# One wait per ring slot in the first norm's statistics of a graph-network kernel

**Profile.** The page is one execution under the profiler, slowest core; times in us unless marked ns, Lnnn a source line. Parts: engine busy times, 40 slices in busy tenths (PEclk is TensorE's granted clock), DMA queues, the critical chain, the costliest instruction groups (busy, mean ns, idle before and its releaser), DMA issues.

```text
span 1117.8 us, 12792 instructions
## 1 busy us (share of the span) xinstructions
PE 826.1 (74%) x3789; PEld 645.7 (58%) x3789; DVE 641.6 (57%) x1725; ACT 331.7 (30%) x801; POOL 585.3 (52%) x515
## 2 busy tenths in 40 slices
PE   1288897889878888998487586677881177799990
PEld 0165675666656566776366475566661155677770
DVE  3177756576656566663045353344447977888880
ACT  0234554555445544675222122122220000000000
POOL 6666544555355545410377778777760000077774
PEclk9766878878887887999799898899886578999995
DMA  8646767667676768646447657657556555455641
GB/s 254 203 144 211 241 200 237 208 216 218 205 218 198 227 195 247 193 154 221 161 159 275 210 203 240 230 203 267 197 189 225 209 192 172 118 169 170 195 145 60
DMA packets 111585, 222.93 MB, mean 199 GB/s; under 512 B 28443, under 2 KB 85996, under 8 KB 100510
## 3 DMA queue, kind: packets, MB, share of 16 engines
q1 hardware_dynamic: 62014, 144.86, 39.9%
q0 software_dynamic: 23520, 51.56, 14.8%
q10 hardware_dynamic: 25984, 25.69, 6.6%
HBM read 132.11 MB, written 102.66 MB: 210 GB/s over the span
## 4 chain that ended last, share of the span: by engine, by line
PE 41%; POOL 16%; DMA 15%; DVE 13%; issue 11%; ACT 1%; SPq 0%; DVEq 0%; POOLq 0%; ACTq 0%
PE bank L864 35%; POOL ringA L403 7%; DMA store<-h,slot_gather 5%; POOL store L403 5%; DMA ringA<-in_x,src_gather 5%; DVE small L846 3%; PE bank L957 2%; DMA flags<-cont 2%; PE bank L927 2%; DVE ringA L826 1%; POOL ringC L403 1%; DVE store L835 1%; DMA q<-ringC 1%; PE bank L1029 1%; POOL out_x L447 1%
## 5 line engine op out<-in xcount | busy, mean ns | idle before, releaser
L864 PE MATMUL bank<-Wkv_sb,small 128*128 128x256 f32 x784 | 202.9, 406 | 0.0
L447 POOL DMA_INDIRECT out_x<-store,out_scatter x98 | 98.7, 1008 | 176.4 <-DVE store L835 153.5
L864 PEld LDWEIGHTS bank<-Wkv_sb,small 128*128 128x128 f32 x784 | 154.0, 207 | 19.7 <-issue 0.2
L403 POOL DMA_INDIRECT ringC<-in_x,dst_gather x98 | 92.6, 945 | 125.5 <-DVE ringB L632 109.4
L736 DVE TENSOR_TENSOR work<-bank,ringA 128x256 f32<-128x256 f32 x98 | 41.4, 423 | 189.7 <-PE bank L864 189.5
L403 POOL DMA_INDIRECT ringA<-q,last_gather x98 | 104.7, 1068 | 81.6 <-DMA q<-ringC 52.0
L403 POOL DMA_INDIRECT store<-h,slot_gather x98 | 120.8, 1233 | 29.8 <-issue 29.8
L403 POOL DMA_INDIRECT ringA<-in_x,src_gather x84 | 82.2, 979 | 99.0 <-ACT store L524 91.3
L864 PE MATMUL bank<-W_sb,small 128*128 128x256 f32 x392 | 128.9, 462 | 0.0
L864 PE MATMUL bank<-Wo_sb,small 128*128 128x256 f32 x392 | 109.2, 402 | 26.5 <-DVE store L835 24.5
L864 PE MATMUL bank<-Wq_sb,small 128*128 128x256 f32 x392 | 116.2, 424 | 3.9 <-ACT ringC L478 3.9
(11 more groups left out here) (145 smaller groups left out, 1445.1 us busy)
## 6 DMA issues: line engine op xcount, KB each, us to landing
bulk<-in_x SPq DMA_DIRECT2D x34, 1152.0 KB, 6.7
out_x<-bulk SPq DMA_DIRECT2D x34, 1152.0 KB, 5.3
ringB<-x SPq DMA_DIRECT2D x14, 896.0 KB, 5.9
ringC<-in_x SPq DMA_DIRECT2D x7, 1152.0 KB, 5.7
out_x<-ringC SPq DMA_DIRECT2D x7, 1152.0 KB, 6.9
x<-ringB SPq DMA_DIRECT2D x14, 512.0 KB, 3.7
h<-ringB ACTq DMA_DIRECT2D x14, 512.0 KB, 8.0
q<-ringC ACTq DMA_DIRECT2D x14, 512.0 KB, 9.0
```

Of the source, the lines that this page charges most:

```text
L403: pool.indirect_dma_start(to, None, table, bass.IndirectOffsetOnAxis(ap=at, axis=0), **more).then_inc(landed, 16)
L447: pool.indirect_dma_start(out, bass.IndirectOffsetOnAxis(ap=out_i[:, t:t + 1], axis=0), store[:, t * D:(t + 1) * D], None, bounds_check=N ...
L864: return nc.tensor.matmul(o, lhsT, rhs, start=start, stop=stop)
```

**Starting point.**

- median of 3 runs: 1119.32 us (1116.95 to 1125.88)
- the profiled execution: 1119.58 us, its span 1117.8 us
- mean granted clock of TensorE: 0.855
- busy: PE, PEld: 826.1 us (74%), 645.7 us (58%)
- busy: DVE, ACT, POOL: 641.6 us (57%), 331.7 us (30%), 585.3 us (52%)
- DMA: 222.93 MB, mean 199 GB/s

**Task.**

```python
h = jnp.maximum(_layernorm(x, axis=-1), 0.0)
x = x + _L0_gnn_ref(h, L0_gnn_weight, src, dst, edge_weight)      # relu(segment_sum(w * (h @ W)[src], dst))
h = jnp.maximum(_layernorm(x, axis=-1), 0.0)
x = x + _L1_gnn_ref(h, edge_attr_64, src, dst, Wq, Wk, Wv, W1, b1, W2, b2, Wo, bo)
...
score = jnp.einsum('ehd,ehd->eh', Q[dst], K[src]) / np.sqrt(HD)
score = score + jax.nn.relu(efeat @ W1 + b1) @ W2 + b2
m = jax.ops.segment_max(score, dst, num_segments=n)
ex = jnp.exp(score - m[dst])
alpha = ex / jax.ops.segment_sum(ex, dst, num_segments=n)[dst]
out = jax.ops.segment_sum(alpha[:, :, None] * V[src], dst, num_segments=n) @ Wo + bo
```

**Patch.** A semaphore for each of the 14 ring slots takes the place of one for each half of the ring. Each gather adds to its own, and VectorE waits in front of each slot's statistics for that slot's gather. The wait for `var1` stays at j = 0.

```diff
-        x_in = sem2("xsrc_in")
+        x_in = [sem(f"xsrc_in_{i}") for i in range(2 * J)]
...
-                        fetch(A(ab * J + j), x, (first_i if a < 2 else sg_i)[:, t:t + 1], x_in[ab])
+                        fetch(A(ab * J + j), x, (first_i if a < 2 else sg_i)[:, t:t + 1], x_in[ab * J + j])
...
                         if j == 0:
                             need(dve, var1, n - 1)
-                            dve.wait_ge(x_in[nb], 16 * J * (nh + 1))
+                        dve.wait_ge(x_in[nb * J + j], 16 * (nh + 1))
                         nc.vector.bn_stats(st1[:, nb, j, :], A(nb * J + j)).then_inc(bn1, 1)
```

**Effect.** New time over old: 0.943, so faster.

The changed kernel takes 1055.86 us (median of 4 runs, 1053.08 to 1060.77), the kernel before 1120.0 beside it: a ratio of 0.943 (95% interval 0.937 to 0.948), so faster. The profiled execution of after takes 1055.31 us, its span is 1053.5, and the mean granted clock rises from 0.855 to 0.884. The spans differ by 64.3 us. The last row of L650, which ends the edge stage, moves from 516.75 to 453.41, by 63.3: nearly the whole gain lies in this stage, and what follows only starts sooner.

A forecast was written before the change was run, and what follows sets the result against it. TensorE needs 25.1 us a turn in the edge stage; middle turns lose 10.8 to a gather wait and a held compare. The stage was to end at 430 instead of 516.75, 87 us less: 1032 us, range 995 to 1070.

The forecast's parts named there:

- main case: Edge stage: slot waits shorten the start and middle turns, the hold returns from turn 4; 1032 us, chance 0.62.
- the second rival: DMA replaces the wait: turns 2 to 10 stay at 34.9 us, only the start gains; 1076 us, chance 0.16.
- Middle turn, 31.0 us: Edge-stage middle turns: the wait at slot 0 goes, the held compare's gap stays; 31.0 us instead of 35.9.
- The hold stays, once GpSimd's backlog is gone: VectorE's compare (L715) beside GpSimd's bulk add: held at full price without backlog, from turn 4 to 10, 5.8 us.
- the first rival: No hold: the compare escapes the add, turns 2 to 10 take 26 us; 996 us, chance 0.14.
- The start: Turn 0: scale of group 0 made sooner, GpSimd goes on 4.35 us sooner; turn ends near 56, 26 us gained.
- The backlog: Turns 1 to 3: while GpSimd is behind, its add holds nothing; turns take 26, 27 and 27 us.
- DMA: Edge stage: shares of 0.81 to 0.93 needed, against 0.72 in turn 10; thin cover, gathers and stores land later.
- Added waits at nothing: VectorE's seven waits a group instead of one: taken as 0, bounded by 0.1 us each, 84 of them, 8 us.
- The last turns: End of the edge stage: turn 11 takes 27 us instead of 32.0, turns 12 and 13 unchanged at 50.2 together.
- the replacement: VectorE is held as long by the next addition in its queue, nothing gained; 1119 us, chance 0.05.
- The slower case: GpSimd becomes the bound, each slot stops for its gather, turns take 44 us; 1161 us, chance 0.03.

The follow-up runs named there:

- the two versions in which nothing is held after turn 0: Changed kernel without GpSimd's bulk add in the edge stage: 991.67 us; changed kernel with bulk adds of units 2 to 13 on VectorE: 992.32 us.
- the run says that alone it is worth 11: Changed kernel with own-slot waits for groups 0 to 2 alone, all seven gathers awaited at slot 0 from group 3 on: 1106.33 us, 0.990.
- the version with the add in the first slot: Changed kernel with GpSimd's bulk add behind the first pair of gathers instead of the fourth, from turn 0 on: 1003.67 us, 0.902.

**Why the prediction was right, and where its steps were off.**

The forecast was 1032 us, the measurement 1055.86; it lies in the range of 995 to 1070, and the mechanism is the forecast's own. But it lies outside the 1015 to 1045 that the prediction gave its own main case: the bounds there were 25.1 to 31 for turns 2 and 3 and a hold one turn sooner, and these turns took 36.2 and 33.6 with the hold two turns sooner. The wider range reaches up for the sake of the second rival (1076), whose mechanism did not occur, so that the number fell inside it is partly luck; by the number alone that rival is the nearer one, 20 us off against 24, and only the rows of the middle turns and the fall of the wait decide for the forecast. (The rows that the prediction reads as turns 5 and 6 are those of turns 6 and 7: turn 5 ends at 253.02 in the kernel before, turn 6 at 287.86. Nothing in the sum hangs on it.)

- *Middle turn, 31.0 us.* Right: turns 4 to 10 take 218.9 us against 217. The wait at slot 0 is gone, and the gap behind the held compare is 3.50 us where 3.65 had been worked out.
- *The hold stays, once GpSimd's backlog is gone.* Right, with nine compares held. The sentence of the Trainium skill that was weighed there (SBUF — State Buffer, Who interferes with whom) is not borne out by these recorded starts: the compare of turn 2 starts at 108.31, ahead of the add at 108.55, and yet ends behind it. To the time without a hold, the first rival's 996 us, the two versions in which nothing is held after turn 0 come close: 991.67 and 992.32.
- *The start.* Right: turn 0 ends at 55.43, forecast 56. The second rival counted the start, turn 1 with it, as a gain that stands by itself (1076 us); the run says that alone it is worth 11.
- *The backlog.* This is the step that failed: "hold at full price wherever GpSimd has no backlog, and nothing where it has one". Turns 1 to 3 were to take 26, 27 and 27, and took 30.3, 36.2 and 33.6: 20.1 us of the 23.4 by which the stage's end was off (453.4 against 430). GpSimd's times were right up to turn 2 (its add forecast at 107.7, found at 108.55); the two adds behind it, forecast at 130.4 and 153.1, came at 142.38 and 173.56. Wrong was that an add which misses the compare holds nothing: it may hold another instruction of VectorE instead. The add at 61.87 held L683 for 4.25 us, that at 84.34 held L653 for 3.56. With these delays the compare of turn 2 came at 108.31 instead of 99.8, onto the add, and the hold was back two turns sooner; that the delays alone put it there is an argument from the times, since without the two holds the compare still met the add, which had moved forward as well (100.37 and 100.61). Turn 3, forecast free, was held already. Some of turn 1's share is the late gather told under *DMA*.
- *DMA.* The worry that a share above 0.72 is out of reach fell: 0.90 to 0.92 for 180 us on end. Over short stretches the cover was as thin as feared. From 50 to 62 us the DMA share is above 1.0 in five of six slices of 2 us, and the gathers issued then have this row of issues (count, median us to landing):

```profile
ringA<-in_x,src_gather POOLq DMA_INDIRECT x5, 6.7
```

  6.7 us, not the 2.8 of the prediction: the gather of turn 1's slot 0, issued at 52.13, releases VectorE at 60.47, after the wait of 3.27 us. It does not come again later, since from there a gather has some 20 us.
- *Added waits at nothing.* Right: five of nine turns with seven waits take 25.1 us, as turn 12 with none.
- *The last turns.* Turn 11 took 28.7, forecast 27, with its compare still held in part; turns 12 and 13 50.2, as forecast; all that follows the stage took 600.1 us behind it, and 601.1 before.

The other rivals: the replacement (1119) fell, as no other row of VectorE took over the wait. The slower case (1161) fell: the wait by slot showed in only ten places, all before 61 us.

**What to carry to other kernels.**

A semaphore that counts a whole group makes the first user wait for the last transfer; one semaphore per slot costs nothing measurable here and gives each transfer a turn's slack. Where a GpSimd operation runs beside VectorE, list everything on VectorE that may fall into its time, not only the instruction that is held today: once a wait goes, the two engines shift against each other and the hold finds another victim, small instructions among them, and in a place where more may hang on it. Before moving such an operation elsewhere, look for idle time of the other engine that it fits into: an add of 2.5 us in VectorE's wait for TensorE was worth as much as leaving it out.

**What the runs showed of the hardware that was not expected.**

An add on GpSimd holds instructions of 128 x 7 values until it ends, just as it holds a compare of 98 x 896: 4.25 and 3.56 us for what takes 0.17. The Trainium skill (SBUF — State Buffer, Who interferes with whom) says that a VectorE instruction with two inputs in SBUF contends with a GpSimd one that reads there; L683 is of that kind, and the trace agrees with 4.25 us. L653 has one input and is held too, for 3.56 us. Statistics and additions from PSUM ran on beside the add at 0.40 us each, and a pair of scans at 0.84.

TensorE's granted clock fell without any gap in its recorded work. In the version with the add in the first slot, TensorE from 185 to 216 us, and windows of it (columns as above):

```profile
185.44 1.85 PE L864 MATMUL bank<-W_sb,hid 128*128 128x8 f32 x16
...
188.60 1.68 PE L864 MATMUL bank<-W_sb,small 128*128 128x256 f32 x4
...
190.50 1.89 PE L864 MATMUL bank<-Wq_sb,small 128*128 128x256 f32 x4
...
194.79 1.03 PE L864 MATMUL bank<-Wq_sb,small 128*128 128x256 f32 x4
...
215.39 1.03 PE L864 MATMUL bank<-W_sb,small 128*128 128x256 f32 x4
```

```profile
188.00:190.00 2.00, 2.00 (x9) 1.62 (x9) 1.42 (x5) 1.09 (x2) 1.70 (x2) 0.71 1.05 331
190.00:192.00 2.00, 2.00 (x7) 1.44 (x5) 1.27 (x4) 0.37 (x1) 1.30 (x2) 0.50 0.98 300
```

The engine is recorded as busy without a break, but sixteen matmuls of 8 columns run from 185.44 to 187.29; behind them the clock is 1.2 GHz for some 3 us, and four matmuls that take 1.03 us at 194.79 take 1.89 at 190.50. The groups at 188.60 and 190.50 lose 1.5 us against twice 1.03, most of the 1.7 that a turn of 26.8 us has over one of 25.1. The narrow matmuls are not enough to explain it: a turn later the same sixteen run from 212.23 to 214.08, the clock stays at 1.00, the four W matmuls behind them at 215.39 take 1.03, and that turn takes 25.1 us. Why the clock falls in some turns and not in others stays open.
